# A fused Macaron block: the first expert's value matmuls in split passes, and table work moved in among the expert tiles

**Profiler page.** One profiled execution on the slowest core, in us unless ns is written; L12 is line 12 of the kernel. 1 busy time (PEld: TensorE's weight loads), 2 busy tenths in 40 slices (PEclk: granted clock), 3 DMA queues, 4 the chain that ended last, 5 costly groups with the idle time before them and its releaser, 6 DMA issues. The chain is left out here.

```text
span 963.4 us, 17574 instructions
## 1 busy us (share of the span) xinstructions
PE 914.4 (95%) x5045; PEld 696.1 (72%) x5045; DVE 682.7 (71%) x2099; ACT 556.6 (58%) x1255; POOL 592.1 (61%) x566
## 2 busy tenths in 40 slices
PE   6999999999999999999999999899998999989996
PEld 3777777777777767777767777469984676658996
DVE  5767678888888797888898787674442667665443
ACT  5444665666757576674654443236663676625663
POOL 5678868868677686776857876734441244553443
PEclk9999999999999999999999999999999999999999
DMA  6890000000000000000000000436644000005662
GB/s 183 369 397 1 1 1 1 1 1 1 1 1 1 1 1 1 2 0 1 12 1 12 10 4 20 158 104 195 183 130 120 1 16 21 24 32 155 180 180 85
DMA packets 39774, 62.74 MB, mean 65 GB/s; under 512 B 7073, under 2 KB 23266, under 8 KB 37504
## 3 DMA queue, kind: packets, MB, share of 16 engines
q1 hardware_dynamic: 35136, 53.08, 16.9%
q0 software_dynamic: 4544, 8.54, 2.6%
HBM read 34.68 MB, written 27.82 MB: 65 GB/s over the span
## 5 line engine op out<-in xcount | busy, mean ns | idle before, releaser
L384 PE MATMUL bank<-split 128*128 128x512 f32 x544 | 243.2, 447 | 6.1 <-POOL split L1832 3.6
L386 PE MATMUL bank<-split 128*128 128x512 f32 x544 | 214.0, 393 | 0.0
L385 PE MATMUL bank<-split 128*128 128x512 f32 x544 | 213.1, 392 | 0.0
L917 ACT ACTIVATE sil<-bank 128x512 f32<-128x512 f32 x128 | 76.0, 594 | 146.3 <-PE bank L386 145.9
L384 PEld LDWEIGHTS bank<-split 128*128 128x128 f32 x544 | 102.8, 189 | 35.6 <-issue 9.6
L385 PEld LDWEIGHTS bank<-split 128*128 128x128 f32 x544 | 103.2, 190 | 26.3 <-issue 10.5
L1302 DVE TENSOR_TENSOR act<-bank,sil 128x512 f32<-128x512 f32 x128 | 87.7, 685 | 47.7 <-PE bank L386 25.5
L386 PEld LDWEIGHTS bank<-split 128*128 128x128 f32 x544 | 102.3, 188 | 23.6
L1788 POOL TENSOR_TENSOR act<-act 128x512 f32<-128x512 f32 x64 | 88.5, 1383 | 27.8 <-DVE act L1308 27.7
L1794 POOL TENSOR_TENSOR split<-act,split 128x512 fp32r<-128x512 f32 x64 | 89.7, 1403 | 16.2 <-ACT split L984 15.9
L743 PE MATMUL bank<-xlT,e 128*128 128x128 f32 x624 | 84.2, 278 | 7.7 <-ACT hT_e L1179 4.0
(11 more groups left out here) (319 smaller groups left out, 2004.4 us busy)
## 6 DMA issues: line engine op xcount, KB each, us to landing
e<-e_dram SPq DMA_DIRECT2D x78, 256.0 KB
rows_in<-yw SPq DMA_DIRECT2D x17, 1056.0 KB, 17.6
xin<-rows_in SPq DMA_DIRECT2D x78, 66.0 KB
e<-e_dram SPq DMA_DIRECT2D x4, 512.0 KB, 7.6
x<-rows_out SPq DMA_DIRECT2D x8, 256.0 KB, 4.4
rows_in<-yw,slot_i POOLq DMA_INDIRECT x64, 2.3
rows_out<-ob,ids POOLq DMA_INDIRECT x39
out<-ob,ids POOLq DMA_INDIRECT x39
```

The source lines that it names most:

```text
L384: mm(dst, w[0], m[0], start=start, stop=False, **more)
L385: mm(dst, w[0], m[1], start=False, stop=False, **more)
L386: return mm(dst, w[1], m[0], start=False, stop=stop, **more)
L917: af(sil[(k - 1) % 2][:, :], bank[BH1[STEPS[k - 1][0] % 2]][:, :], ACT.Silu).then_inc(silu_done.sem, 1)
```

**Old kernel.**

| | before |
|---|---|
| time, median of 3 runs | 967.08 us (965.3 to 968.11) |
| profiled execution, its time / its span | 965.14 us / 963.4 us |
| mean granted clock of TensorE | 0.993 |
| busy: TensorE, VectorE, ScalarE, GpSimd | 914.4 (95%), 682.7 (71%), 556.6 (58%), 592.1 us (61%) |
| value matmuls, line 444 | 128 records, 58.8 us busy |
| split passes, lines 384, 385, 386 | 544 records each, 243.2, 213.1, 214.0 us busy |
| GpSimd subtraction for a low part (line 1794), mean of one | 1403 ns |
| ScalarE silu of one tile (line 917), mean of one | 594 ns |
| VectorE product in SBUF (line 1308), mean of one | 943 ns |

**Task.**

```python
# L0 ffn, called before and after the attention; x = x + 0.5 * ffn(layernorm(x))
h1 = base1[None] + SCALING * einsum('etr,efr->etf', einsum('td,erd->etr', t, a1), b1)
h3 = base3[None] + SCALING * einsum('etr,efr->etf', einsum('td,erd->etr', t, a3), b3)
act = silu(h1) * h3
out_e = einsum('etf,df->etd', act, w2) + SCALING * einsum('etr,edr->etd', einsum('etf,erf->etr', act, a2), b2)
out = einsum('te,etd->td', weights, out_e)          # two of 8 experts have a weight
...
# L1 ffn: one of 8 experts by token
for e in range(E):
    h = relu(xln @ w1[e] + b1[e])
    ffn = ffn + onehot[:, e:e+1] * (h @ w2[e] + b2[e])
```

**Patch.** In the eight slots in which the attention's middle block has work (`s.a_up is not None`), the first expert's values are computed with `mm3`. Its operands are new: `firsts[j]`, four pairs of tiles; ScalarE copies the high parts (`first_high_of`), GpSimd subtracts for the low parts of `j` = 0 and 1 and VectorE for `j` = 2 and 3 (`first_low_of`). In the other slots the values stay plain fp32. Room and semaphores are found by other aliases: the masked tiles `ua` and `ud` get two buffers each, some semaphores are merged, `split` grows from 43 to 53 tiles. `choices`, the part of the tables that picks each later tile's bias, scale and shift, is cut into seven pieces by tile number `t`, which VectorE runs behind the relu of the first seven tiles, in both calls.

```diff
@@ TensorE, value(js)
+                    n = s.a_up
                     for j in js:
-                        pe.wait_ge(*act_done(g, STEP[j, 0]))
-                        last = mm(bank[BV][:, :], a2[:, j, :], act0[j][:, :], start=j == 0, stop=j == J - 1)
+                        if n is None:
+                            pe.wait_ge(*act_done(g, STEP[j, 0]))
+                            last = mm(bank[BV][:, :], a2[:, j, :], act0[j][:, :], start=j == 0, stop=j == J - 1)
+                        else:
+                            pe.wait_ge(*(first_low(n, j + 1) if j < 2 else last_low(n, j - 1)))
+                            last = mm3(bank[BV][:, :], tuple(w[:, rows(j)] for w in a2s), firsts[j], j == 0, j == J - 1)
@@ ScalarE
+                def first_high_of(j):
+                    if s.a_up is None:
+                        return
+                    act.wait_ge(*act_done(g, STEP[j, 0]))
+                    act.wait_ge(*v_ready(g - 1, 1))
+                    af(firsts[j][0], act0[j][:, :], ACT.Copy).then_inc(first_high.sem, 1)
...
                 a_high()
+                first_high_of(0)
+                first_high_of(1)
                 silu(3)
...
                 mask(1)
+                first_high_of(2)
                 silu(6)
...
                 a_mid(1)
+                first_high_of(3)
                 a_gate(1)
@@ VectorE
+                def first_low_of(j):
+                    if s.a_up is None:
+                        return
+                    dve.wait_ge(*first_high(s.a_up, j + 1))
+                    v.tensor_tensor(firsts[j][1], act0[j][:, :], firsts[j][0].bitcast(F32), ALU.subtract
+                                    ).then_inc(last_low.sem, 1)
...
                     dve.wait_ge(*maskT_saved(q, 1))
-                    dve.wait_ge(*u_low(q - 1))
-                    v.tensor_tensor(ua[i][:, :], u_bank(q, i)[:, :], mT0[:, :], ALU.mult).then_inc(u_masked.sem, 1)
+                    dve.wait_ge(*h3_ready(q - 2))
+                    v.tensor_tensor(ua[p][i], u_bank(q, i)[:, :], mT0[:, :], ALU.mult).then_inc(u_masked.sem, 1)
...
                 a_leaky(0)
+                first_low_of(2)
                 masked(0)
+                first_low_of(3)
                 act(7)
                 masked(1)
                 act(8)
@@ GpSimd
+                def first_low_of(j):
+                    if s.a_up is None:
+                        return
+                    pool.wait_ge(*first_high(s.a_up, j + 1))
+                    pool.tensor_tensor(out=firsts[j][1], in0=act0[j][:, :], in1=firsts[j][0].bitcast(F32), op=ALU.subtract
+                                       ).then_inc(first_low.sem, 1)
...
                 total(0)
                 total(1)
+                first_low_of(0)
                 sums_low(g, 0)
...
                 r_scale(s.r_stat)
+                first_low_of(1)
                 up_low(q, 0, 0)
@@ VectorE, the tables
-            def choices(call):
-                ... (seven to nine operations in one chain)
+            def choices(call, t):
+                halves = (slice(0, J // 2), slice(J // 2, J))
+                if t == 0: ... (one_e, three operations)
+                if t in (1, 2): ... (chosen, half of J, one product)
+                if t in (3, 4): ... (eb1t, half of J, one reduction)
+                if t == 5: ... (two products with lng and lnb)
+                if t == 6: ... (two reductions, to lngt and lnbt)
@@ VectorE, expert(n0, n1, n2), behind the relus of tile n1
+                    choices(n1 // NT, t)
@@ VectorE, the program
             tables(0)
+            dve.wait_ge(late_made.sem, 4)
             bias_parts()
-            dve.wait_ge(prod_saved.sem, 4)
-            choices(0)
             tiles(0, 3, expert)
...
             tables(1)
-            choices(1)
             tiles(1, 3, expert)
```

More of the change, by code:

```diff
@@ L112, in build @@
         wT = [sb(f"wT{i}", [P, S]) for i in range(2)]
-        ua, ud = [sb(f"ua{k}", [P, S]) for k in range(2)], [sb(f"ud{k}", [P, S]) for k in range(2)]
         sil = [sb(f"sil{i}", [P, S]) for i in range(2)]
-        act0 = [sb(f"act0{j}", [P, S]) for j in range(J)]
         r1 = sb("r1", [P, S]); r2 = sb("r2", [P, S]); oT = sb("oT", [P, S])
-        w1, w3, b1, b3 = act0
         w2 = oT
@@ L159, in build @@
         yn_l = [yn_f, yn_a]
-        zT, pr_, pT = mT1, act0[0:2], act0[2:4]
         vu = [z, h2]
         nb_l = sb("nb_l", [P, T]); nmx = sb("nmx", [P, 2]); rs = sb("rs", [P, 2]); rsi = sb("rsi", [P, T])
-        with nc.sbuf_tensor("split", [P, 43 * S], F32R) as split:
+        with nc.sbuf_tensor("split", [P, 53 * S], F32R) as split:
             def part(n):
@@ L169, in parts @@
                 return part(n), part(n + 1)
[L171 to L178, removed]
+            w1s, w3s, b1s, b3s = (parts(17 + 2 * i) for i in range(4))
+            a1s, a3s = (tuple(split[:, 25 * S + (k + i) * P:25 * S + (k + i + 1) * P] for k in range(2)) for i in (0, 2))
+            ts = [parts(26), parts(28)]
+            uas, uds = ([[(part(30 + 4 * p + 2 * k + i), part(9 + 4 * p + 2 * k + i)) for i in range(2)] for p in range(2)] for k in range(2))
+            gs = [(part(38 + j), part(j)) for j in range(J)]
+            w2s, a2s = parts(42), parts(44)
+            hTs = part(46), part(4)
+            firsts = [(part(47 + j), part((5, 6, 51, 52)[j])) for j in range(J)]
         act1 = [sb(f"act1{j}", [P, S]) for j in range(J)]
+        hT = sb("hT", [P, S])
+        act0 = [sb(f"act0{j}", [P, S]) for j in range(J)]
         act_ = [act0, act1]
-        hT = sb("hT", [P, S])
+        with nc.sbuf_tensor("masked_u", [P, 8 * S], F32) as masked_u:
+            ua, ud = ([[masked_u[:, (4 * p + 2 * k + i) * S:(4 * p + 2 * k + i + 1) * S] for i in range(2)] for p in range(2)] for k in range(2))
+        w1, w3, b1, b3 = act0
+        zT, pr_, pT = mT1, act0[0:2], act0[2:4]
         yT = [tT, hT]
@@ L222, in build @@
         routing_constants, rows_zeroed = sem("routing_constants", 8 + E), sem("rows_zeroed")
-        prod_ready, prod_saved, scaled, hT_low, weight_high, weight_low, weight_rest = (
-            sem("prod_ready"), sem("prod_saved"), sem("scaled"), sem("hT_low"), sem("weight_high"), sem("weight_low"), sem("weight_rest"))
-        bn_f, stat_f, rstd_f, normed_f, ynT_f = sem("bn_f", 4), sem("stat_f"), sem("rstd_f", 2), sem("normed_f"), sem("ynT_f")
+        prod_ready, late_made, scaled, hT_low, weight_high, weight_low, weight_rest = (
+            sem("prod_ready"), sem("late_made"), sem("scaled"), sem("hT_low"), sem("weight_high"), sem("weight_low"), sem("weight_rest"))
+        bn_x, stat_f, rstd_f, normed_f, ynT_f = sem("bn_x", 4), sem("stat_f"), sem("rstd_f", 2), sem("normed_f"), sem("ynT_f")
         t_ready, t_low, logits_ready, top2_steps = sem("t_ready"), sem("t_low"), sem("logits_ready"), sem("top2_steps", 9)
-        onehots, delta, tanh_done, slot_w = sem("onehots", 2), sem("delta"), sem("tanh_done"), sem("slot_w", 2)
+        onehots, delta, slot_w = sem("onehots", 2), sem("delta"), sem("slot_w", 3)
         maskT_ready, maskT_saved, mdiff_ready = sem("maskT_ready", 3), sem("maskT_saved", 3), sem("mdiff_ready")
@@ L231, in build @@
         h1_ready, h3_ready, silu_done, act_done = (sem(n, 8) for n in ("h1_ready", "h3_ready", "silu_done", "act_done"))
-        weighted = sem("weighted", 4)
+        weighted, first_high, first_low, last_low = sem("weighted", 4), sem("first_high", 4), sem("first_low", 2), sem("last_low", 2)
         summed, sum_high, sum_low, v_ready, r_done, r_ready = sem("summed", 4), sem("sum_high", 4), sem("sum_low", 4), sem("v_ready", 2), sem("r_done", 2), sem("r_ready")
@@ L253, in build @@
         tab_steps, tabs_ready, beyond_steps, beyond_ready = (
-            sem("tab_steps", 18), sem("tabs_ready"), sem("beyond_steps", 2), sem("beyond_ready", 2))
+            sem("tab_steps", 20), sem("tabs_ready"), sem("beyond_steps", 2), sem("beyond_ready", 2))
         tile_in = [sem(f"tile_in{i}", 16) for i in range(IN)]
         wts_in = [sem(f"wts_in{i}", 16) for i in range(WT)]
-        e2_loaded, eb2_steps = sem("e2_loaded"), sem("eb2_steps", 6)
+        e2_loaded = sem("e2_loaded")
         tile_T, xlT_saved, hid_ready, relu_act, relu_dve, o_ready, ob_ready = (
@@ L264, in build @@
         fetched = [sem(f"fetched{i}", 16) for i in range(NCH)]
-        bn_l, stat_l, rstd_l, normed_l, ynT_l = (
-            sem("bn_l", 4), sem("stat_l"), sem("rstd_l", 2), sem("normed_l"), sem("ynT_l"))
+        stat_l, rstd_l, normed_l, ynT_l = sem("stat_l"), sem("rstd_l", 2), sem("normed_l"), sem("ynT_l")
         yT_saved, zT_ready, zT_saved, v1_ready, v1_saved = (
@@ L401, in products @@
                 tr(bank[3][:, 0:E * J], eb1r[:, :], ident[0:E * J, 0:E * J]).then_inc(prod_ready.sem, 1)
-                pe.wait_ge(prod_saved.sem, 1)
+                pe.wait_ge(late_made.sem, 1)
                 mm(bank[2][:, 0:P], wq_l1[:, :], wak[:, :], start=True, stop=True).then_inc(prod_ready.sem, 1)
```

(74 more changed lines are left out.)

**Outcome.** The edit hardly moved the run time (-0.27%).

| | before | after |
|---|---|---|
| time, medians of 20 runs each, same chip | 966.34 us | 964.02 us |
| ratio after to before, 95% interval | | 0.9973 (0.9966 to 0.998) |
| profiled execution, its time / its span | 965.14 / 963.4 us | 963.78 / 962.1 us |
| busy: TensorE, VectorE, ScalarE, GpSimd | 914.4, 682.7, 556.6, 592.1 us | 908.5, 697.1, 571.9, 615.6 us |

What follows compares the result with a forecast made beforehand. TensorE was taken to bound the first layer, where most of the change acts. 967.1 - 5.5 (values) + 1.0 (given back to VectorE) - 0.3 (choices cut) = 962.3 us, expected between 960.2 and 966.0 us.

Steps and rivals of the forecast that it cites:

- the outcome that was held most likely: Whole kernel: faster by over 0.3%, chance 0.70; within 0.3% had 0.24, slower by over 0.3% had 0.06.
- The price of a value matmul: First layer, TensorE: 0.86 us plain, 0.69 us in three passes; 0.17 us saved on each of 32 matmuls, 5.5 us.
- What would be given back to VectorE: First layer's changed slots: TensorE arrives earlier at VectorE's results and waits, so 1.0 us of the saving is lost.
- VectorE's two subtractions fit in its wait for TensorE: Changed slots: two subtractions, 0.7 to 1.7 us each, should fit ahead of a 2.06 us wait for TensorE.
- The gain of 0.3 us from cutting the choices: Start of expert tiles: pieces free TensorE's 0.35 us wait for a relu behind the choices; 0.3 us saved.
- doubled masks and merged semaphores change nothing on the path: Double-buffered masks and fewer semaphores were forecast to change nothing on the path; no term in the sum.
- The opposite outcome: Changed slots: VectorE's subtractions delay activations, scans and mix by 1.4 us, 0.7 us net each; some 972.7 us; slower 0.06.

**Why the prediction was right in its direction and range, and too large in its size.**

A slot is one round of the first layer's pipeline; slots 5 to 12 hold the changed values. The main cause: three split passes take less of TensorE than a plain fp32 matmul, on the engine that sets the end. Between the same two marks ahead of and behind these eight slots the layer is 3.3 us shorter (355.46 us, was 358.79); with the values changed alone they are 3.27 us shorter and the kernel takes 963.4 against 967.1 us, and with everything else changed and the values left as they were they are 0.00 us shorter and it takes 967.2 against 967.1 us. The whole change came to 2.6 us (1.9 to 3.3), where 4.8 us had been forecast; the outcome that was held most likely, faster by over 0.3%, was just missed with 0.27%.

**The price of a value matmul (0.86 us plain, 0.69 us in three passes, 5.5 us in all) was right.** Two matmuls went from 1.72 to 1.37 us, 5.6 us over 32 matmuls. Reading the plain one from the late start of its follower, and not from its records, was what made this possible: one record of 0.59 us, or the mean of its group, taken for a whole matmul would have priced plain fp32 at less than three passes, while each matmul has two such records that overlap.

**What would be given back to VectorE (1.0 us) was the step that was mis-sized: it was 2.3 us**, 5.6 less the 3.3 that stayed. The mechanism had been named: TensorE now arrives earlier at results of VectorE. Its size was set at 1.0 us by looking at two places in two slots. In slot 9 TensorE's wait for the attention's mix (VectorE's product `z`) grew from 0.56 to 1.22 us, nearly all that the slot had won. There VectorE also copies the row counters (1.25 us); with that copy moved to slot 2 the wait went to nothing, and the same stretch took 354.3 us, 4.5 us less than before. What had not been followed is where VectorE's chain goes on. In slot 11 it reaches TensorE through GpSimd, which multiplies the scan's result and only then subtracts for the last sum: 0.45 us of new waiting, and about 0.1 us in each of slots 6 to 10. These chains begin at the second up product (the matmul whose result VectorE masks for the experts' low-rank part), ahead of the values in program order, so shorter values do not start them earlier within the same slot. These waits make about 1.6 of the 2.3 us; the rest lies in smaller steps in slots 10, 11 and 13.

**That VectorE's two subtractions fit in its wait for TensorE was right for slot 8, and was carried too far.** The wait there fell from 2.06 to 0.68 us. In slots 11 and 12 it had been 1.34 and 1.62 us, about what the two subtractions take (1.4 us), with TensorE now arriving earlier, and it is gone. Without the two subtractions the stretch was 0.64 us shorter in all, nearly all of it in slots 11 and 13 (the path into slot 13 was not followed), while the two waits of slots 9 and 11 stayed at 1.2 and 0.45 us. GpSimd's and ScalarE's additions were not taken away, so what they cost by themselves is open.

**The gain of 0.3 us from cutting the choices rested on a wait that not every execution has.** The wait of 0.35 us for a relu at the first tiles was read from one trace in which TensorE ran at half of its clock between 622 and 625 us. VectorE waited 1.27 us there for TensorE's last counts, and its tables came 0.9 us late against the tiles. In a second trace of the unchanged kernel the clock there was 1.00, VectorE waited 0.38 us and TensorE had no wait for a relu; nor had it with the values changed alone and the choices in one piece. What cutting does was forecast rightly: with the choices in pieces and the values as before the clock fell in the same way, VectorE's tables were as late, and the fourth tile began 5.71 us behind the first where it had been 6.33 us. The time shows nothing of it: that kernel took 967.2 against 967.1 us, ratio 1.0003 (0.9987 to 1.0019). A gain of 0.3 us is neither shown nor ruled out.

**That doubled masks and merged semaphores change nothing on the path was right**: the slots took 358.79 us with and without them. The opposite outcome, VectorE's subtractions holding up the activations in every slot, did not come: no slot of the eight is longer by more than 0.1 us than before, though in slots 5, 11 and 12 VectorE has no wait left.

**What to carry to other kernels.**

When an engine that sets the end gets shorter by a fraction of a microsecond per round, list for each round every result that it takes from another engine, with how early it comes, and follow each back to the instruction that releases its chain; what is saved beyond the smallest of these leads comes back as a wait, unless the release moves too. One round's slack does not stand for all: the round in which a rare extra task fell into the chain gave its saving back here. A wait of a few tenths that stands next to a stretch of low clock or behind a transfer should be seen in a second execution before it is counted as a gain.

**What the runs showed of the hardware.**

The slots of the first layer repeat within 0.06 us each between executions of the same program, while the start (first two slots) differed by 0.9 us between two traces of the unchanged kernel. The granted clock was 0.77 from 15 to 30 us in one and 0.74 in the other. In the first TensorE stood at half clock (1.2 GHz) from about 21 to 28 us; it fell in a stretch without a matmul, from 20 to 22 us. In the second it stood at half clock twice, from about 13 to 16 us and from about 23 to 30 us, with the same instructions. The Trainium skill, "TensorE: Matmul & The Clock Gate", "What's actually happening", says that how many matmuls of one kernel run at the low clock varies from run to run with the gate's phase at its start. The two traces agree in that the start varies, by 0.9 us; they do not show the phase.

VectorE's product of two 128x512 tiles in SBUF took 0.69 us with GpSimd idle and 1.72 us before, 1.75 us after where it began while GpSimd was at a sum of two such tiles (339.56 before, 338.76 after). Its product of a PSUM bank and a tile took 0.69 us beside the same work (319.89 before). The Trainium skill, "GPSIMD Engine Reference", "Specifications", names contention for VectorE instructions with two SBUF inputs; the durations here agree. It also goes the other way: in slot 9 VectorE's added subtraction began at 375.54 and took 0.68 us, and GpSimd's, begun at 375.59, took 1.78 us where it took 1.29 us at most other places.

The second call's 39 tiles took between 81.1 and 83.5 us in eight traces, with the same number of tiles, at waits that fall on other tiles each time. That spread of 2.4 us is nearly as large as the whole gain.
